# A graph network's second edge loop: products of gathered vectors with the edge vector on ScalarE instead of VectorE

## The edit

The one product of 128x384 on VectorE (`e1` times `a1`, into `dots`) is removed. ScalarE makes `dots` by twelve copies of 128x32, each scaled by a number of its partition, at the end of its step, for group k-3. VectorE waits for all twelve ahead of the first sum of `dots`. ScalarE waits for the gathered rows and, since there is one buffer of `dots`, for the `vals` of the group before.

```diff
-        PRODUCTS = 5
+        PRODUCTS = 4
+        dots_ready = sem("dots_ready")
...
@@ scalar engine, at the end of body(k), behind the two gelus @@
+                if live(3):
+                    g = k.back(3)
+                    act.wait_ge(rows_gathered[g.slot(NX)], g.uses(NX, 16 * TG))
+                    at_least(act, vals_ready, g.back(1).uses())
+                    for t in range(TG):
+                        for c in range(3):
+                            nc.scalar.activation(dots[:, t, c, :], rows[:, g.slot(NX), t, MUL * (c + 1):MUL * (c + 2)], ACT.Copy,
+                                                 scale=edge4[:, bass.ds(g.index(TG, t), 1), c + 1:c + 2].rearrange("p t c -> p (t c)")).then_inc(dots_ready, 1)
@@ vector engine @@
-                        nc.vector.tensor_tensor(dots[:, :, :, :], e1, a1, ALU.mult).then_inc(products, 1)
                         dve.wait_ge(scaled_ready, g.uses(1, TG))
                         nc.vector.tensor_tensor(scal[:, :, :], w[:, :, 2 * MUL:3 * MUL], e0, ALU.mult).then_inc(products, 1)
-                        dve.wait_ge(products, g.index(PRODUCTS, 1))
+                        dve.wait_ge(dots_ready, g.uses(1, 3 * TG))
                         nc.vector.tensor_tensor(dot[:, 0, :, :], dots[:, :, 0, :], dots[:, :, 1, :], ALU.add).then_inc(products, 1)
                         nc.vector.tensor_tensor(to[:, :, 0:MUL], scaled[:, s, :, 0:MUL], e0, ALU.mult)
-                        dve.wait_ge(products, g.index(PRODUCTS, 3))
+                        dve.wait_ge(products, g.index(PRODUCTS, 2))
...
-                        dve.wait_ge(products, g.index(PRODUCTS, 4))
+                        dve.wait_ge(products, g.index(PRODUCTS, 3))
                         nc.vector.tensor_tensor(to[:, :, D + V3:DX], dot[:, 1, :, :], w[:, :, 3 * MUL:4 * MUL], ALU.mult).then_inc(vals_ready, 1)
```

## What the kernel has to compute

```python
e0 = feat0[edge_src]                      # 32 scalars a node
e1 = feat1[edge_src]                      # 32 vectors of 3 a node
ea0 = edge_attr[:, :1]
ea1 = edge_attr[:, 1:4]
h = gelu(edge_scalar_attr @ W_mlp1 / sqrt(8))
h = gelu(h @ W_mlp2 / sqrt(64))
w00, w01, w10, w11 = h @ Wp_00, h @ Wp_01, h @ Wp_10, h @ Wp_11
out0_a = w00 * e0 * ea0
out0_b = w11 * sum(e1 * ea1[:, None, :], -1) / sqrt(3)     # the change is in e1 * ea1
out1_a = (w01 * e0)[:, :, None] * ea1[:, None, :]
out1_b = w10[:, :, None] * e1 * ea0[:, :, None]
n0, n1 = segment_sum of the products by edge_dst
```

## Baseline

| | |
|---|---|
| time, median of 3 | 4314.51 us (4306.51 to 4315.69) |
| the profiled execution's own time | 4316.34 us |
| its span | 4314.6 us |
| second loop | from about 2202 us to about 4293 us |
| busy over the span | PE 79%, DVE 75%, POOL 74%, PEld 54%, ACT 41% |
| ACT busy, 3000 to 3500 us | 142.53 us of 500 |
| DVE busy, 3000 to 3500 us | 411.47 us of 500 |
| PE busy, 3000 to 3500 us | 402.98 us of 500, granted clock 0.96 |

### Its profile

How to read it: one execution, slowest core, us unless ns; L and a number is a source line. 1 busy time by engine, 2 the same in 40 slices (tenths; PEclk the granted TensorE clock), 3 DMA queues, 4 the chain that set the end, 5 groups by cost and what they waited for, 6 DMA issues and landing times. The chain is left out here.

```text
span 4314.6 us, 64148 instructions
## 1 busy us (share of the span) xinstructions
PE 3401.4 (79%) x14998; PEld 2323.7 (54%) x14998; DVE 3238.6 (75%) x10180; ACT 1782.2 (41%) x5061; POOL 3176.8 (74%) x3251
## 2 busy tenths in 40 slices
PE   2878787778788778888668788888878778888786
PEld 2445455445455445555446556656556556665555
DVE  4557777777777777777667878878888888888887
ACT  1455555556555555556522222222222222222322
POOL 5677777777777777777367777777777777777775
PEclk6999999999999999999779999999999999999998
DMA  6655555555555555555212222222222222222222
GB/s 197 186 146 141 141 147 144 146 144 146 147 143 140 145 145 147 143 143 147 76 39 55 54 55 53 54 55 55 55 54 54 55 55 54 56 54 53 56 54 72
DMA packets 327846, 432.34 MB, mean 100 GB/s; under 512 B 132339, under 2 KB 217543, under 8 KB 327336
## 3 DMA queue, kind: packets, MB, share of 16 engines
q0 software_dynamic: 103168, 211.49, 19.2%
q1 hardware_dynamic: 224008, 216.62, 18.1%
q10 hardware_dynamic: 288, 0.04, 0.0%
HBM read 411.20 MB, written 16.65 MB: 99 GB/s over the span
## 5 line engine op out<-in xcount | busy, mean ns | idle before, releaser
L228 POOL DMA_INDIRECT ahead_rows<-feat,ahead_idx x1612 | 1610.8, 999 | 503.1 <-issue 490.6
L185 POOL DMA_INDIRECT ring_rows<-xl,ring_idx x1612 | 1540.3, 956 | 536.0 <-issue 516.8
L1597 PE MATMUL conv_sums_ps<-conv_vals,conv_onehot 128*128 128x256 f32 x3224 | 871.2, 417 | 391.6 <-DVE conv_vals L1698 390.6
L1635 ACT ACTIVATE conv_scaled<-conv_w_ps,c_xT 128x64 f32<-128x64 f32 x1612 | 373.5, 314 | 1484.1 <-PE conv_w_ps L1604 1479.9
L1597 PEld LDWEIGHTS conv_sums_ps<-conv_vals,conv_onehot 128*128 128x128 f32 x3224 | 619.1, 202 | 617.5 <-DVE conv_vals L1698 518.3
L1107 DVE SCALAR_TENSOR_TENSOR attn_leaky<-attn_pre_ps,c_b_r,attn_fifth 128x512 f32<-128x512 f32 x403 | 301.6, 748 | 427.7 <-ACT attn_fifth L990 421.5
L941 PE MATMUL attn_sums_ps<-attn_msg,attn_onehot 128*128 128x136 f32 x3224 | 479.3, 295 | 155.6 <-DVE c_acc_attn L1042 151.9
L990 ACT ACTIVATE attn_fifth<-attn_pre_ps,c_b_r 128x512 f32<-128x512 f32 x403 | 276.1, 685 | 760.3 <-PE attn_pre_ps L932 755.7
L941 PEld LDWEIGHTS attn_sums_ps<-attn_msg,attn_onehot 128*128 128x128 f32 x3224 | 427.4, 201 | 183.0 <-issue 175.6
L994 ACT ACTIVATE attn_far<-c_iota,c_dst_pos 128x128 f32<-128x128 f32 x1612 | 510.2, 390 | 0.6
L1687 DVE TENSOR_TENSOR c_W<-ahead_rows,c_xT 128x384 f32<-128x384 f32 x403 | 224.5, 557 | 361.6 <-DMA ahead_rows<-feat,ahead_idx 361.3
(11 more groups left out here) (221 smaller groups left out, 4490.0 us busy)
## 6 DMA issues: line engine op xcount, KB each, us to landing
c_xT<-in_attrT SPq DMA_DIRECT2D x403, 256.0 KB
attn_rel<-rel_group SPq DMA_DIRECT2D x403, 126.0 KB
ring_rows<-xl,ring_idx POOLq DMA_INDIRECT x1612
ahead_rows<-feat,ahead_idx POOLq DMA_INDIRECT x1612, 2.6
attn_xr_win<-xr_parts SPq DMA_DIRECT2D x403, 31.5 KB
ahead_radial<-in_radial_halves SPq DMA_DIRECT2D x101, 64.0 KB, 2.1
attn_limit<-limit SPq DMA_DIRECT2D x403, 16.0 KB
xr_parts<-set_parts SPq DMA_DIRECT2D x13, 384.0 KB, 2.9
```

Of the source, the lines that this page charges most:

```text
L185: pool.indirect_dma_start(self.rows[:, b, t, :], None, self.q["xl"][:, :], bass.IndirectOffsetOnAxis(ap=self.idx[:, s.slot(2), j * TG + t: ...
L228: pool.indirect_dma_start(self.rows[:, k.slot(U), t, :], None, self.q["feat"][:, :], bass.IndirectOffsetOnAxis(ap=self.idx[:, bass.ds(k.in ...
L1597: last = nc.tensor.matmul(to, onehot[:, g.slot(2), t, :], vals[:, g.slot(2), t, :], start=wins > 1 or t == 0, stop=wins > 1 or t == TG - 1)
L1635: nc.scalar.activation(scaled[:, g.slot(2), t, :], w_ps[:, g.slot(2), t, 0:2 * MUL], ACT.Copy, scale=edge4[:, bass.ds(g.index(TG, t), 1), ...
```

## Measured

Change in run time: +47.2%.

The changed kernel takes 6353.4 us (8 runs, 6350.17 to 6356.76); the kernel before takes 4315.57 us beside it. The ratio is 1.4725, 95% interval 1.4709 to 1.4741: 2038 us more, or 2038 / 403 = 5.06 us a group.

The account below looks back on a forecast made before the run. The prediction took a closed ring through vals, sums, gelus and copies to bound the second loop: 8.8 us, with low clock 10.0, in place of 5.2 us a group. 403 x 4.8 = 1935 us more gave 6250 us, between 5600 and 6900.

Parts of the forecast that it names:

- GpSimd sets the pace, so relieving VectorE gains nothing: Second loop: GpSimd's gathers and issue gaps take 5.2 us a group; taking the product off VectorE gains nothing by itself.
- The ring is closed and 8.8 us long: Second loop, one vals to the next: 4.4 us sums through gelus, 2.6 copies, 1.8 VectorE; 1450 us more at full clock.
- About a third of the clock's penalty, 10.0 us a group: TensorE's low clock after idling: all low gives a 12.4 us ring; about a third estimated, 1935 us more in all.
- The way to the other side: the ring isn't closed, 4312 us: ScalarE's copies run a step ahead of the sums, GpSimd still sets 5.2 us; chance of within 0.2%: 0.02.

## Review

### Why the prediction was right, and which term was mis-sized

**The main cause.** The twelve copies stood at the end of ScalarE's step, behind work that waits for the sums of the group before, and the `vals` of a group (the products that TensorE sums) waited for them. That closed a ring from one group's `vals` to the next, 8.8 us long at TensorE's full clock where GpSimd's gathers had set 5.2 us a group. Moving the same copies to the start of ScalarE's step, with nothing else changed, gave 4320.85 us beside 4325.41 for the kernel before. The change as made took 6353.4 beside 4315.57. So the place of the copies is all of the loss. Of the 2038 us, 1462 are the ring at the full clock; the rest is the low clock over part of TensorE's work, behind the idle time that the ring leaves it.

**GpSimd sets the pace, so relieving VectorE gains nothing.** Right. In the kernel before, the product stood in this line of VectorE:

```profile
3010.60 0.56 DVE L1687 TENSOR_TENSOR c_W<-ahead_rows,c_xT 128x384 f32<-128x384 f32 x1 [0.69 <-DMA ahead_rows<-feat,ahead_idx]
```

With the copies first, VectorE was busy 365.30 us of 500 where it had been 411.47, and the time stayed within 0.2% of before. VectorE had waited 88.0 us of 500 for gathered rows anyway. On the price of moving it, the Trainium skill ("ScalarE: Activation LUTs", section "Rules for kernel authors") advises VectorE and not ScalarE for a multiplication. The trace agrees: the one product of 128x384 took 0.56 us on VectorE, and the twelve copies of 128x32 that replace it took 2.65 us on ScalarE. But that ratio isn't what made the kernel slow.

**The ring is closed and 8.8 us long.** Right, in its parts too. The prediction had 4.4 us from the start of the sums to the end of the gelus and at most 2.6 us for the copies, which took 2.65. It had 1.8 us for VectorE's products, and from its first sum to the end of `vals` they took 1.83. With TensorE's idle time in the changed kernel filled by matmuls that add nothing to the result, the granted clock was 1.00 and the step 8.79 us; that kernel took 5787.11 us beside 4325.41, so the bare ring costs 1462 us, where the prediction had 403 x 3.6 = 1451.

**About a third of the clock's penalty, 10.0 us a group.** This is the term that was mis-sized. The prediction put the penalty of the low clock, over all of TensorE's part, at 3.6 us, without saying from which rows, and guessed that a third of it, 1.2 us, would be paid. The step was 10.24 us, so 1.45 us were paid, 40% of the 3.6, or 6353.4 - 5787.1 = 566 us in all where 403 x 1.2 = 484 were forecast. (In the loop's first step the clock was low through nearly all of TensorE's part, and it took 11.84 us, 3.05 us above 8.79.) And a share of the penalty is the wrong form. The low clock lay over the sums alone (3.44 us against 1.99), while the weights and the small layers ran at the full clock. When the ring was made 0.53 us shorter (the same twelve copies ahead of the two gelus) or about 0.8 us shorter (four of the twelve copies left out), the kernel took 6347.7 and 6348.5 us, where a fixed price of the clock would have given 6135 and 6015: the low clock's cost grew to 1.99 and 2.29 us, and the step stayed at 10.25 us. The near hit in the total, 6250 against 6353.4, owes something to luck in this term.

**The way to the other side: the ring isn't closed, 4312 us.** It was closed in the change. The kernel with the copies at the start of ScalarE's step shows what an open ring gives, 4320.85 us.

**Rivals that fell.** ScalarE's added work, or its reads of the same rows, were not the cause: the kernel before with the same twelve late copies into columns that nothing reads took 4327.04 us, ratio 1.0002. What was not tried is a second buffer of `dots`, with the copies made a step earlier.

### What to carry to other kernels

In a pipeline over several engines, an instruction moved to another engine takes that engine's place in the order. Follow the waits from one group's result to the next group's same result; if the walk comes back after one group, its length and not any engine's busy time is the pace. Where the moved work only needs data that is there early, put it ahead of what waits for the last group: here the place alone was worth about 2030 us.

If such a ring leaves TensorE idle for some us in each step, look at the granted clock over the first matmuls behind the gap before counting on a gain. A cut of the ring by 6 and by 10% brought nothing here, and idle time filled with useless matmuls brought 566 us.

### What the runs showed of the hardware

In the changed kernel the granted clock was at its low level (0.50, 1.2 GHz) behind an idle gap of TensorE of 4.88 us in nearly every step, and was back at 1.00 (2.4 GHz) before the weights, after 3.0 us of sums. With the idle time filled and a gap of mostly 1.24 us it stayed at 1.00. The length of the gap alone doesn't decide it: in the kernel before, 52 of the 403 groups had sums slowed by the low clock, with gaps ahead of them as short as 1.28 us (there the clock fell to 0.50 only 0.4 us after the sums had begun), while other groups' sums ran at the high clock behind gaps of up to 2.52 us. There GpSimd set the pace, and the clock was 0.96 from 3000 to 3500 us. The Trainium skill ("TensorE: Matmul & The Clock Gate", section "HAM oscillation — how this bites in real kernels") tells of a kernel whose wait for a transfer between two bursts of matmuls throttles the clock again each time. The trace of the changed kernel agrees, with its 4.88 us of waiting for `vals` in place of a transfer.

Unexpected was that loop and clock settle against each other. The change's ring is 8.8 us long at the full clock; with the copies ahead of the gelus it is 8.3, and with four copies left out 8.0 (both worked out from the gaps, 4.35 and 4.05 us in place of 4.88). All three ran at 10.24 or 10.25 us in most steps (10.22 to 10.23 us on average over the loop), and the first came there by halving its distance at each step (1.60, 0.80, 0.40, 0.21, 0.10 us). Why at 10.24 us stays open. How far that holds for shorter or longer rings wasn't tried.

ScalarE's copies of 128x32 last 0.33 us each but start 0.21 us apart: twelve in 2.65 us.
